# Reordering GpSimd, ScalarE and VectorE in the software pipeline of a gated cross-attention kernel

**Trace summary.** How to read it: one execution, slowest core, us unless ns; L and a number is a source line. 1 busy time by engine, 2 the same in 40 slices (tenths; PEclk the granted TensorE clock), 3 DMA queues, 4 the chain that set the end, 5 groups by cost and what they waited for, 6 DMA issues and landing times. The chain is left out here.

```text
span 1541.6 us, 33180 instructions
## 1 busy us (share of the span) xinstructions
PE 1391.8 (90%) x14308; PEld 930.9 (60%) x14386; DVE 746.9 (48%) x1342; ACT 567.4 (37%) x823; POOL 332.1 (22%) x434
## 2 busy tenths in 40 slices
PE   6567888888888887679999999999999999999997
PEld 3335555555555554456676676676667766766764
DVE  2257888888888897554441231311411411412303
ACT  0366766776676663245411111121112111111110
POOL 2235544445554443121200000000000000000000
PEclk9789999999999999879999999999999999999999
DMA  9422444444444335166420020020100200200100
GB/s 349 149 102 77 141 124 136 120 126 119 131 144 125 94 85 158 55 218 210 167 83 1 1 83 1 15 69 1 55 29 1 83 1 1 83 1 1 55 1 28
DMA packets 77658, 131.87 MB, mean 86 GB/s; under 512 B 10696, under 2 KB 44232, under 8 KB 77512
## 3 DMA queue, kind: packets, MB, share of 16 engines
q1 hardware_dynamic: 71824, 116.52, 23.8%
q10 hardware_dynamic: 5688, 13.22, 2.3%
HBM read 93.01 MB, written 18.87 MB: 73 GB/s over the span
## 5 line engine op out<-in xcount | busy, mean ns | idle before, releaser
L1220 DVE TENSOR_TENSOR hT<-h,hT 128x512 bf16<-128x512 f32 x80 | 56.3, 704 | 458.4 <-ACT hT L1146 457.6
L1387 PE MATMUL yb<-down_hi,hT 128*128 128x512 bf16 x985 | 231.7, 379 | 2.0
L1167 ACT ACTIVATE h<-ub 128x512 f32<-128x512 f32 x64 | 38.2, 596 | 420.7 <-PE ub L1368 420.7
L1387 PEld LDWEIGHTS yb<-down_hi,hT 128*128 128x128 bf16 x1024 | 100.2, 98 | 110.9
L1368 PE MATMUL ub<-xT_hi,up_hi 128*128 128x256 bf16 x1024 | 132.7, 273 | 0.3 <-DVE h L1285 0.3
L1368 PE MATMUL ub<-xT_lo,up_hi 128*128 128x256 bf16 x1024 | 132.7, 273 | 0.0
L1368 PE MATMUL ub<-xT_hi,up_lo 128*128 128x256 bf16 x1024 | 132.7, 273 | 0.0
L1387 PE MATMUL yb<-down_lo,hT 128*128 128x512 bf16 x512 | 121.0, 379 | 0.0
L1368 PEld LDWEIGHTS ub<-xT_hi,up_hi 128*128 128x128 bf16 x1024 | 100.1, 98 | 17.2 <-issue 0.5
L1368 PEld LDWEIGHTS ub<-xT_hi,up_lo 128*128 128x128 bf16 x1024 | 100.2, 98 | 11.6
L1368 PEld LDWEIGHTS ub<-xT_lo,up_hi 128*128 128x128 bf16 x1024 | 100.2, 98 | 11.6
(11 more groups left out here) (213 smaller groups left out, 2545.0 us busy)
## 6 DMA issues: line engine op xcount, KB each, us to landing
vbd<-vT SPq DMA_DIRECT2D x224, 68.0 KB
x_tiles<-in_x SPq DMA_DIRECT2D x16, 512.0 KB, 5.2
ctxa<-in_ctx SPq DMA_DIRECT2D x16, 512.0 KB, 7.1
ctxT<-in_ctx_t SPq DMA_DIRECT2D x16, 512.0 KB, 4.0
ctxc<-in_ctx SPq DMA_DIRECT2D x16, 512.0 KB, 3.7
cmix<-in_ctx_mix SPq DMA_DIRECT2D x32, 256.0 KB, 3.8
x_scratch<-x3o ACTq DMA_DIRECT2D x16, 512.0 KB, 4.2
x_tiles<-x_scratch SPq DMA_DIRECT2D x16, 512.0 KB, 6.0
```

The costliest lines, as they stand in the source:

```text
L1167: act.activation(h32[b][:], ub[:, b, :], ACT.Relu).then_inc(S["relu_done"], 1)
L1220: dve.tensor_tensor(half_[:, 1, :], h32[b][:], half_[:, 0, :], ALU.subtract).then_inc(S["hid_lo"], 1)
L1387: ins = pe.matmul(yb[:, r, HALF * h:HALF * h + HALF], hT[n % 2][:, xa, k, P * r:P * r + P], w[wa][:, k0 + k, HALF * h:HALF * h + HALF], st ...
```

**Old kernel.**

| what | value |
|---|---|
| median of 3 runs | 1543.29 us (1542.85 to 1546.66) |
| profiled execution: time, span | 1543.37 us, 1541.6 us |
| 300 to 400 us: busy TensorE, VectorE, ScalarE, GpSimd | 87.25, 87.25, 69.36, 49.34 us |
| granted TensorE clock, same stretch | 1.00 |
| one step (scaling of y at 406.83 and at 440.60) | 33.77 us |
| VectorE in that step: idle before the moments of x2, before the silu product | 2.18 us, 1.22 us |
| VectorE: transpose of probs ending before that first wait | 409.13, 0.94 us |
| VectorE: division of unit 2 (L683 to L691), then transpose | 420.13 to 421.24, 0.94 us |
| TensorE: third score group of the step (L842, first) | 403.82 |
| ScalarE: sum and square of the next tile | 408.50, 411.44 |

**Reference program.**

```python
x = x + tanh(g_xattn[0]) * L0_xattn(ctx, ctx, layernorm(x))    # channel attention, 128 x 128
x = x + tanh(g_ffn[0])   * L0_ffn(layernorm(x))                # int8-quantized SwiGLU: gate, up, silu, down
x = x + tanh(g_xattn[1]) * L1_xattn(layernorm(x), ctx)         # 8 heads, window of 16 positions
x = x + tanh(g_ffn[1])   * L1_ffn(layernorm(x))                # second phase: relu^2 MLP and experts
```

**Change tried.** Three lists are reordered, and no operation is added or removed. On GpSimd the upper masks of k move from the step that computes k to the next one, ahead of the other work (their tile index there is c instead of d); the addition of x2 comes before the mean of the next tile; the deviation of the next tile comes before the lower masks. On ScalarE the copies of the two transposed quantized activations (`copy_q`) move up: the first ahead of the sum, the second ahead of the copy of k and the square. On VectorE the division of unit 2 comes ahead of the two factors of the gate.

```diff
--- before.py
+++ after.py
@@ -446,25 +446,27 @@
                             if b:
                                 pool.wait_ge(S["qx_ready"], b * 2 - 1 + n)
                             pool.tensor_tensor(xs[n][:], xb[:], inv[:], ALU.mult).then_inc(S["xs_ready"], 1)
+                    if C:
+                        if c:
+                            pool.wait_ge(S["s_done"], c * UNITS)
+                        pool.wait_ge(S["kz0_ready"], H4 * (c + 1))
+                        masks(KH, UP, "kz1_ready")
+                    if DD:
+                        pool.wait_ge(S["y_read"], d + 1)
+                        pool.tensor_tensor(x2[p][:], x2[p][:], x1[p][:], ALU.add).then_inc(S["x2_ready"], 1)
                     if i + 1 < T:
                         mean_a(i + 1)
                     if DD:
-                        pool.wait_ge(S["y_read"], d + 1)
-                        pool.tensor_tensor(x2[p][:], x2[p][:], x1[p][:], ALU.add).then_inc(S["x2_ready"], 1)
                         rstd("c", 2, d)
+                    if i + 1 < T:
+                        deviation_a(i + 1)
+                    if DD:
                         pool.wait_ge(S["k_copied"], d + 1)
                         if d == 0:
                             pool.wait_ge(product_stored, 16 * KL)
                         if C:
                             pool.wait_ge(S["s_done"], c * UNITS + 3)
                         masks(0, KH, "kz0_ready")
-                    if i + 1 < T:
-                        deviation_a(i + 1)
-                    if DD:
-                        if C:
-                            pool.wait_ge(S["s_done"], c * UNITS + UNITS)
-                        pool.wait_ge(S["kz0_ready"], H4 * (d + 1))
-                        masks(KH, UP, "kz1_ready")
                     if B:
                         pool.wait_ge(S["gact_ready"], b + 1)
                         pool.wait_ge(S["gu_read"], b + 1)
@@ -588,10 +590,12 @@
                         round_up(b, 1)
                     if C:
                         exponential(c, 2)
+                    if B:
+                        copy_q(b, 0)
                     if i + 1 < T:
                         sum_a(i + 1)
                     if B:
-                        copy_q(b, 0)
+                        copy_q(b, 1)
                     if DD:
                         act.wait_ge(S["k_done"], d + 1)
                         if d:
@@ -600,8 +604,6 @@
                             .then_inc(S["k_copied"], 1)
                     if i + 1 < T:
                         square_a(i + 1)
-                    if B:
-                        copy_q(b, 1)
                     if E:
                         act.wait_ge(S["x3_ready"], e + 1)
                         act.dma_start(x3_dram[e], x3o[:]).then_inc(S["x3_stored"], 16)
@@ -776,6 +778,8 @@
                         dve.tensor_tensor(x1[p][:], big1[:], xin[p][:], ALU.add).then_inc(S["x1_ready"], 1)
                         dve.wait_ge(S["x1_ready"], a + 1)
                         moments(x1[p], a, 1, "b")
+                    if C:
+                        divide(c, 2)
                     if B:
                         dve.wait_ge(S["gate_done"], b + 1)
                         dve.scalar_tensor_tensor(gact[:], big0[:, 0:I0], small_b[:, 2:3], wsg[:], ALU.mult,
@@ -784,7 +788,6 @@
                         dve.scalar_tensor_tensor(uact[:], big0[:, I0:2 * I0], small_b[:, 3:4], wsu[:],
                                                  ALU.mult, ALU.mult).then_inc(S["gu_read"], 1)
                     if C:
-                        divide(c, 2)
                         turn_probs(c, 3)
                     if B:
                         dve.wait_ge(S["tanh_done"], b + 1)
```

**Predicted.** The prediction took VectorE to set the first phase's pace, with two waits for GpSimd; 2.4 us a step over about 14 steps gave 34 us, less 5 us, second phase unchanged: 1514 us, range 1503 to 1530.

**Outcome.** Run time went down by 1.8%.

The changed kernel takes 1517.52 us (1515.99 to 1518.15), the one before 1544.55 us (1542.85 to 1546.66) on the same chip: 27.0 us less, a ratio of 0.9823 with a 95% interval of 0.9806 to 0.9840. The profiled execution has a span of 1516.3 us.

A forecast was written before the change was run, and what follows sets the result against it.

The forecast's parts named there:

- x2 ahead of the mean: First phase, GpSimd: x2 added earlier cuts VectorE's wait before the moments from 2.18 to about 0.5 us, 1.7 a step.
- Masks out of the product's way: Feed-forward gate: with the upper masks moved, about 0.5 of VectorE's 1.22 us wait for GpSimd stays; 0.7 us a step less.
- TensorE must follow; the copies help: First phase: TensorE, busy 87.25 of 100 us, must keep up; two earlier ScalarE copies free its bank earlier; no separate size.
- The division ahead of the factors: VectorE, gate: with the 1.1 us division moved, only a 0.94 us transpose covers the 1.28 us product; about 0.5 us stays.
- The sum: First phase: 2.4 us a step over about 14 full steps, 34 us, less 5 us for TensorE's limit and pipeline ends.
- The slow side: ScalarE's late square delays GpSimd: a 4.5 us slip costs about 3.6 us a step, net 1.2, 1560 us; slower, chance 0.04.

**Why the prediction was right, and what it had too small.**

**The main cause.** The change gains 27.0 us because it shortens VectorE's waits for GpSimd and at the same time lets TensorE forward, by the two copies that ScalarE makes earlier, so that no wait for TensorE replaces them. Neither half does it alone: GpSimd's new order by itself gave 1534.17 us (10 us gained), the new order on ScalarE and VectorE by itself 1559.16 us (15 us lost), both together 1517.52 us from 1544.55 us. The copies are what the first half lacks: with the whole change but VectorE's division put back the kernel took 1519.06 us, and it differs from GpSimd's new order by itself in the copies alone: 15.1 us. In a steady step VectorE waited 3.40 us before and 1.17 us after, and the step went from 33.77 to 31.70 us.

**x2 ahead of the mean: right, with its size.** The prediction put the wait before the moments at 0.5 instead of 2.18 us. It measured 0.53. The addition of 2.4 us now starts when the scaled y is there, and what remains is what VectorE's division and transpose, 2.05 us together, do not cover. This is the larger part, given the copies: with the orders of ScalarE and VectorE changed and, on GpSimd, only x2 put first, the kernel took 1522.16 us against 1546.06 us for the kernel before beside it, 23.9 us of the 27.0.

**Masks out of the product's way: right as a wait, smaller as a gain.** The prediction put the gain from moving the masks at 0.7 us a step, with 0.5 us of the wait of 1.22 us left; 0.65 us is left. With the masks (and the deviation) put back in the otherwise changed kernel the product cost 1.28 us of waiting, but the step grew by only 0.4 us, since about 0.2 us was given back: in their new place the masks meet VectorE's subtraction for `qi`, which takes 0.59 us in the mean instead of 0.41 us. (The 0.4 us is read from the traces; the intervals of the two kernels' ratios overlap.)

**"TensorE must follow; the copies help": the direction right, the weight much too low.** The prediction expected the earlier copies to free TensorE's bank sooner. It gave the copies no term of their own and only a discount of 5 us for TensorE. Without the copies VectorE waits 2.0 us a step for TensorE, most of what the x2 wait and the product wait gave up (2.9 us), because the second copy of q stands behind the copy of k and the square on ScalarE, TensorE's windows (the matmuls that make v) wait 1.3 us for its bank, and gate and up end late. With the copies moved up these windows begin without that wait. No run moved one copy without the other. The trace of before held this already (timeline 400 to 440 us):

```profile
413.63 0.71 PE L858 MATMUL tbank<-wv,ctxc 128*128 128x128 f32 x4 [1.28 <-ACT quT L540]
...
417.54 1.89 PE L965 MATMUL big<-up_w_or_fc_lo,quT 128*128 128x512 bf16 x8
```

The up matmuls ended at 419.43 and VectorE took the second factor at 419.47, without a wait but with no room either. Here the engine that arrived just in time was the next limit.

**The division ahead of the factors: a cost that was not one.** The prediction charged the division's new place with the 0.5 us left before the silu product. With the division put back that wait was gone and the time was 1519.06 us, no faster: a wait of 0.53 us for TensorE's scores came in its place. From the last transpose of probs to the next scores TensorE takes 3.36 us, about as long as VectorE's work up to there with the wait in it (3.55 us); shortening VectorE's side alone brought nothing.

**The sum: near, and in part by luck.** Forecast: 2.4 us a step over 14 steps, 34 us, less 5 us for TensorE's own limit and the ends of the pipeline. Measured: 2.07 us a step. What was too large is the term of the masks, 0.7 us against 0.4 us; over 14 steps the 2.4 us were 4.6 us too much. The 5 us taken off happened to make up for that. They were put there for TensorE, which cost nothing in the steady steps, and for the ends, which cost about 1.7 us (14 steps of 2.07 us are 29.0 us, and 27.3 us were gained).

From the first scaling of y to the last, 15 steps, it was 503.3 us before and 476.0 us after, 27.3 us less, and the medians differ by 27.0 us. The filling of the pipeline gained more than a steady step (the first of these steps went from 33.9 to 30.3 us; there the two waits for GpSimd fell from 4.9 and 5.1 us to 2.5 and 2.3 us), and the draining lost. The last of the steps grew from 32.0 to 34.3 us, as VectorE waited there 6.32 us instead of 3.66 us for the first values.

The rows of that step, VectorE first, then the queue of SyncE (timeline of the changed kernel, 545 to 585 and 550 to 580 us):

```profile
565.81 0.94 DVE L667 TENSOR_TENSOR shifted<-sbank,top 128x752 f32<-128x752 f32 x1
573.08 0.26 DVE L685 RECIPROCAL rden<-pvbank 128x16 f32<-128x16 f32 x1 [6.32 <-PE pvbank L884]
```
```profile
556.75 0.38 SPq L382 DMA_DIRECT2D inv_gate_or_gamma<-in_fc_w  x1
...
558.73 0.47 SPq L384 DMA_DIRECT2D x_tiles<-x_scratch  x1
559.72 0.69 SPq L350 DMA_DIRECT2D vbd<-nbv  x1
```

Five loads of 512 KB for the second phase are issued just ahead of the small transfers that place v. TensorE's values begin at 570.98, 14.2 us after the first load; in the kernel before they began at 599.12, 13.5 us after the first load at 585.62. Counted from the scaling of y, VectorE came to this wait 1.0 us sooner than before and the first transfer that places v was issued 0.75 us sooner, yet the values began 0.8 us later, so the gain there turned into waiting. That the loads delay the placing was read from this coincidence; no run moved them.

The rest of the longer wait, 0.9 us, is TensorE's own time. From the first matmul of the values to VectorE's reciprocal it is 2.10 us, with a granted clock of 0.50 (1.2 GHz) from 570.9 to 573 us; between 566 and 571 us TensorE had been busy for 0.42 us. In the kernel before it was 1.20 us, with a granted clock of 1.00 (2.4 GHz) from 599 to 601 us; between 594 and 599 us TensorE had been busy for 3.72 us.

**The slow side did not come.** The prediction feared a late square on ScalarE that would hold deviation, lower masks and product on GpSimd. The square did move behind the copies, and the deviation waited 0.56 us for it, but GpSimd was through with the lower masks at 430.63 and then waited 1.53 us for the second factor. The masks' new place was early enough, as forecast: the upper masks ended at 411.31, the third score group began at 416.29, 5.0 us later.

The Trainium skill says, in "PSUM — Partial Sum Buffer", section "Engine vs sequencer instructions", that the queues of ScalarE, VectorE and GpSimdE are strict FIFO. The trace agrees: in the kernel before, x2, whose input was ready at 408.10, waited behind a mean of 0.19 us until 409.85, and moving the one line took 1.65 us off VectorE's wait.

**What to carry to other kernels.**

In a pipeline with in-order queues, look for the instruction whose input is long there and that stands behind one that still waits; putting it first adds no work. Before counting the gain, look at what else arrives just in time at the engine that is to be let forward (here the up matmuls, with less than 0.1 us to spare): there the gain of GpSimd's order alone stopped, and the change had to move both. Reorderings need not add up (here 10 us gained and 15 us lost made 27 us gained), so try them together and then take them apart.

**What was not expected of the hardware.**

VectorE's subtraction for `qi`, 128x512 in 0.41 us in the kernel before, took 0.59 us in the mean in the changed kernel and 0.91 us with the division put back. In both it starts while GpSimd makes a mask. GpSimd's masks stand 0.67 us apart when undisturbed (419.34 and 420.01 in the kernel before, with starts of later ones at 420.68 and 421.35). In the changed kernel (timeline of each engine between 408 and 412 us, GpSimd's in windows of 0.5 us, so that the masks stand apart):

```profile
408.44 0.70 POOL L435 TENSOR_SCALAR kz<-kp,headmask 128x512 f32<-128x512 f32 x1
...
409.11 1.53 POOL L435 TENSOR_SCALAR kz<-kp,headmask 128x512 f32<-128x512 f32 x2
...
409.95 0.69 POOL L435 TENSOR_SCALAR kz<-kp,headmask 128x512 f32<-128x512 f32 x1
```
```profile
408.81 0.60 DVE L726 TENSOR_SCALAR qi<-xsi 128x512 bf16<-128x512 f32 x1
```

The subtraction begins 0.37 us into the first mask and ends at 409.41, 0.30 us after the first mask gave way to the second at 409.11; the second mask then takes until 409.95, 0.84 us instead of 0.67. With the division back the subtraction begins at 409.31, 0.04 us after a mask began at 409.27, and takes 0.94 us. In the kernel with GpSimd's order alone it begins at 420.80, 0.07 us before a mask at 420.87, and takes its 0.41 us, while that mask needs 0.88 us. So in these three cases whichever of the two starts first goes through and the other waits for it. With the masks put back, where no mask runs beside it, the subtraction takes 0.41 us again.

The Trainium skill, in "SBUF — State Buffer", section "SBUF: two separate sides", says that VectorE and GpSimd share a port pair under an exclusive lock: of a VectorE instruction in a 2-port perf mode (or with two SBUF inputs, against a GpSimd instruction that reads SBUF) and a GpSimd instruction, whichever starts first has the pair for the whole instruction, and the other fully blocks. These three cases agree, if the subtraction is such an instruction, which no row here shows. Not every VectorE instruction is held up: the transpose of probs behind the subtraction, at 409.34 beside the second and third masks, takes 0.96 us, and 0.94 to 0.97 us elsewhere. For the placing of GpSimd's work it means that here about 0.2 us a step of the masks' gain was lost to a neighbour on VectorE that no semaphore ties to them.
